# The order of the first and last work in a mixture-of-experts stage of a six-stage kernel

### What is the reference?

```python
x = x + _L0_ffn_ref(_layernorm(x, axis=-1), router_W, router_b, sW1, sb1, sW2, sb2, eW1, eb1, eW2, eb2)
# 15 experts, the three with the largest softmax share for each token, plus one shared expert:
#   y = sum over e of share_e * (relu(xn @ eW1[e] + eb1[e]) @ eW2[e] + eb2[e])   (shared: share 1)
```

### What does the change do?

TensorE sums the hidden layer of expert 0 before the logits, in another order of the three products, so that the low part of x is wanted last. Pair 0's second outputs now follow the first hidden sums of pair 1. The turn of the shares and the product with the second bias come at the end of the stage, around the last outputs, and the adds of that product to X come last of all. ScalarE makes the high part of x earlier, and the exponentials after the first hidden layer. VectorE takes over one split of hidden parts from GpSimd. SyncE loads pair 1 ahead of the 4 MB bias. Nine instead of five filler matmuls run while XNT is made.

```diff
@@ SyncE @@
-                load_bias(c, sync, a["fside"])
-                with sync.Fori(1, E // 2) as i:
+                load_pair(1)
+                load_bias(c, sync, a["fside"])
+                with sync.Fori(2, E // 2) as i:
+                    load_pair(i)
@@ ScalarE @@
+                split_weights(0, 0, 0)
+                act.wait_ge(c.ln_ready, k + 1)
+                act.activation(XS[:, 0, :, :], c.XNT[:, :, :], ACT.Copy).then_inc(x_high, 1)
+                split_weights(0, 0, 1)
+                split_weights(0, 1, 0)
+                split_weights(0, 1, 1)
+                act.wait_ge(small_in, 16 * 5)
+                first_hidden(0)
+                act.wait_ge(maxima, 1)
+                for t in range(T):
+                    act.activation(PR[:, t, :], c.ps[:, 7, t * 16:t * 16 + N], ACT.Exp, bias=MX[:, t:t + 1],
+                                   accum_out=SM[:, t:t + 1]).then_inc(exps, 1)
+                split_weights(1, 0, 0)
+                first_hidden(1)
@@ TensorE @@
-                keep_streaming(c, pe, 5)
-                pe.wait_ge(c.ln_ready, k + 1)
-                pe.wait_ge(small_in, 16 * 5)
+                keep_streaming(c, pe, 9)
...
-                        for n, (w, x) in enumerate(TERMS):
+                        for n, (x, w) in enumerate(TERMS):
+                            if first and n == 2 and j == 0:
+                                pe.wait_ge(x_low, 1)
...
-                pe.wait_ge(x_low, 1)
-                for s in range(2):
-                    hidden_sums(0, s)
-                outputs(0, 0)
-                pe.wait_ge(exps, T)
-                outputs(0, 1)
...
+                pe.wait_ge(x_high, 1)
+                hidden_sums(0, 0, True)
+                route()
+                hidden_sums(0, 1)
+                outputs(0, 0)
                 next_hidden(1, 0)
-                pe.wait_ge(added, T)
+                pe.wait_ge(exps, T)
+                outputs(0, 1)
                 next_hidden(1, 1)
                 next_outputs(1, 0)
...
+                turn_shares()
                 next_outputs(E // 2 - 1, 1)
+                output_bias()
@@ GpSimd @@
-                for s in range(2):
-                    split_hidden(pool, 0, s)
-                with pool.Fori(1, E // 2) as i:
+                split_weight(1, 0, 0)
+                pool.wait_ge(h_low, DC)
+                split_hidden(pool, 0, 1)
+                split_weight(1, 0, 1)
+                split_weights(1, 1)
+                with pool.Fori(2, E // 2) as i:
@@ VectorE @@
+                split_hidden(dve, 0, 0)
                 dve.wait_ge(exps, T)
...
+                dve.wait_ge(h_low, 2 * DC)
+                hidden_low(1, 0)
                 add(0, 0)
                 add(0, 1)
-                hidden_low(1, 0)
                 hidden_low(1, 1)
...
+                dve.wait_ge(cw_turned, 1)
+                dve.tensor_copy(CWT[:, :], c.ps[0:E, 0, :]).then_inc(cw_t, 1)
                 add(E // 2 - 1, 1)
+                dve.wait_ge(b2_done, 1)
+                dve.wait_ge(added, E * T)
+                for t in range(T):
+                    dve.tensor_tensor(c.X[:, t, :], c.X[:, t, :], c.ps[:, 2 + t // 2, t % 2 * D:(t % 2 + 1) * D],
+                                      ALU.add).then_inc(added, 1)
```

More of the change, by code:

```diff
@@ L1680, in _, with load_pair @@
                         load_expert(sync, s, s, raw, what)
-                load_bias(c, sync, a["fside"])
-                with sync.Fori(1, E // 2) as i:
+                def load_pair(i):
                     for layer, (raw, _, what) in enumerate(WEIGHTS):
@@ L1701, in split_weights, with first_hidden @@
                     act.activation(parts[:, s, 0, :, :], raw[:, s, :, :], ACT.Copy).then_inc(w_high, 1)
[L1703 to L1713, removed]
-                for s in range(2):
+                def first_hidden(s):
                     act.wait_ge(hidden, s + 1)
@@ L1743, in experts_out @@
                         split_weights(i + 1, 0, 1)
-                split_weights(1, 0, 0)
                 split_weights(1, 0, 1)
@@ L1754, in _, with route, hidden_sums @@
                 norm_tensor(c, pe, k)
-                keep_streaming(c, pe, 5)
-                pe.wait_ge(c.ln_ready, k + 1)
-                pe.wait_ge(small_in, 16 * 5)
[L1758 to L1765, removed]
+                keep_streaming(c, pe, 9)
+                def route():
+                    pe.wait_ge(small_in, 16 * 5)
+                    for t in range(T):
+                        for i in range(DC):
+                            pe.matmul(c.ps[:, 7, t * 16:t * 16 + N], c.XNT[:, i, t * P:(t + 1) * P], RW[:, i, :],
+                                      start=(i == 0), stop=False)
+                        last = pe.matmul(c.ps[:, 7, t * 16:t * 16 + N], c.ones[0:1, 0:P], RB[:, :],
+                                         start=False, stop=True)
+                    last.then_inc(logits, 1)
+                def hidden_sums(i, s, first=False):
                     pe.wait_ge(w_low, 4 * i + s + 1)
                     for j in range(DC):
-                        for n, (w, x) in enumerate(TERMS):
+                        for n, (x, w) in enumerate(TERMS):
+                            if first and n == 2 and j == 0:
+                                pe.wait_ge(x_low, 1)
                             for m in range(DC):
@@ L1784, in outputs, with turn_shares, output_bias @@
                     last.then_inc(y_done[s], 1)
-                pe.wait_ge(x_low, 1)
-                for s in range(2):
-                    hidden_sums(0, s)
-                outputs(0, 0)
-                pe.wait_ge(exps, T)
-                outputs(0, 1)
[L1793 to L1801, removed]
+                def turn_shares():
+                    pe.wait_ge(cw_ready, 2)
+                    pe.wait_ge(h_low, 4 * (E // 2 - 1) + 2)
+                    for t in range(T):
+                        last = pe.transpose(c.ps[0:E, 0, t * P:(t + 1) * P], CW[:, t, :], c.ident[:, :])
+                    last.then_inc(cw_turned, 1)
+                def output_bias():
+                    pe.wait_ge(cw_t, 1)
+                    pe.wait_ge(h_low, 4 * (E // 2 - 1) + 4)
+                    for t in range(T):
+                        last = pe.matmul(c.ps[:, 2 + t // 2, t % 2 * D:(t % 2 + 1) * D], CWT[:, t * P:(t + 1) * P],
+                                         B2[:, :], start=True, stop=True)
+                    last.then_inc(b2_done, 1)
                 def next_hidden(i, s):
@@ L1806, in next_outputs @@
                 def next_outputs(i, s):
-                    pe.wait_ge(added, (i * 2 + s) * T)
+                    pe.wait_ge(added, (i * 2 + s - 1) * T)
                     outputs(i, s)
+                pe.wait_ge(x_high, 1)
[3 more added lines that the diff above has]
+                outputs(0, 0)
                 next_hidden(1, 0)
-                pe.wait_ge(added, T)
+                pe.wait_ge(exps, T)
+                outputs(0, 1)
                 next_hidden(1, 1)
@@ L1823, in _, with split_weight @@
                 pool.memset(CW[:, :, N:E], 1.0).then_inc(cw_ready, 1)
+                def split_weight(i, layer, s):
+                    raw, parts, _ = WEIGHTS[layer]
+                    pool.wait_ge(w_high, 4 * i + 2 * layer + s + 1)
+                    pool.tensor_tensor(parts[:, s, 1, :, :], raw[:, s, :, :], parts[:, s, 0, :, :].bitcast(F32),
+                                       ALU.subtract).then_inc(w_low, 1)
                 def split_weights(i, layer):
-                    raw, parts, _ = WEIGHTS[layer]
                     for s in range(2):
-                        pool.wait_ge(w_high, 4 * i + 2 * layer + s + 1)
-                        pool.tensor_tensor(parts[:, s, 1, :, :], raw[:, s, :, :], parts[:, s, 0, :, :].bitcast(F32),
-                                           ALU.subtract).then_inc(w_low, 1)
+                        split_weight(i, layer, s)
                 split_weights(0, 0)
                 split_weights(0, 1)
-                for s in range(2):
-                    split_hidden(pool, 0, s)
-                with pool.Fori(1, E // 2) as i:
+                split_weight(1, 0, 0)
[4 more added lines that the diff above has]
+                with pool.Fori(2, E // 2) as i:
                     split_weights(i, 0)
@@ L1869, in _ @@
                                          op0=ALU.is_lt, op1=ALU.mult).then_inc(cw_ready, 1)
[L1870 to L1874, removed]
                 def add(i, s):
                     dve.wait_ge(y_done[s], i + 1)
-                    dve.wait_ge(added, i * (2 * T) + T + s * T)
+                    if isinstance(i, int) and i == s == 0:
+                        dve.wait_ge(cw_ready, 2)
+                    else:
+                        dve.wait_ge(added, i * (2 * T) + s * T)
                     for t in range(T):
```

### Where does the old version spend its time?

One profiled execution on the slowest core, in us unless ns is written; L12 is line 12 of the kernel. 1 busy time (PEld: TensorE's weight loads), 2 busy tenths in 40 slices (PEclk: granted clock), 3 DMA queues, 4 the chain that ended last, 5 costly groups with the idle time before them and its releaser, 6 DMA issues. The chain is left out here.

```text
span 1933.7 us, 44526 instructions
## 1 busy us (share of the span) xinstructions
PE 1852.7 (96%) x17446; PEld 1269.7 (66%) x17446; DVE 1560.6 (81%) x2167; ACT 861.8 (45%) x1205; POOL 932.9 (48%) x444
## 2 busy tenths in 40 slices
PE   7999999999879989999999999999999999999788
PEld 4667666666647869866666666667666666666545
DVE  4666766676877746699999999999999999999884
ACT  3666666666632235433434344444443343434401
POOL 0347655665652034116655575547655665557300
PEclk9999999999989889999999999999999999999889
DMA  3000110000030043000000000120000000000000
GB/s 139 10 15 0 49 66 14 0 14 9 7 143 1 2 150 98 28 9 2 14 14 14 7 6 14 31 84 0 14 14 14 0 14 14 14 0 10 14 37 11
DMA packets 27773, 52.80 MB, mean 27 GB/s; under 512 B 4259, under 2 KB 15284, under 8 KB 27188
## 3 DMA queue, kind: packets, MB, share of 16 engines
q1 hardware_dynamic: 27232, 51.57, 8.2%
q10 hardware_dynamic: 468, 0.16, 0.0%
HBM read 51.20 MB, written 0.52 MB: 27 GB/s over the span
## 5 line engine op out<-in xcount | busy, mean ns | idle before, releaser
L358 POOL TENSOR_TENSOR biased_sums<-biased_sums,biased_scores 128x1024 f32<-128x1024 f32 x216 | 513.0, 2375 | 137.9 <-ACT biased_scores L663 118.5
L729 DVE TENSOR_TENSOR biased_scores<-ps,bias 128x1024 f32<-128x1024 f32 x256 | 310.9, 1214 | 35.2 <-PE ps L446 33.9
L743 DVE TENSOR_TENSOR ps<-ps,biased_scores 128x512 f32<-128x512 f32 x480 | 331.6, 691 | 4.1
L750 DVE TENSOR_TENSOR biased_scores<-biased_scores,ps 128x1024 f32<-128x1024 f32 x256 | 304.8, 1210 | 3.4 <-PE ps L504 2.7
L663 ACT ACTIVATE biased_scores<-biased_scores 128x1024 f32<-128x1024 f32 x256 | 263.0, 1052 | 97.2 <-DVE biased_scores L750 95.1
L358 POOL TENSOR_TENSOR plain_sums<-plain_sums,plain_scores 128x1024 f32<-128x1024 f32 x104 | 246.6, 2372 | 60.5 <-ACT plain_scores L663 50.1
L743 DVE TENSOR_TENSOR ps<-ps,plain_scores 128x512 f32<-128x512 f32 x240 | 167.3, 697 | 118.2 <-ACT plain_scores L646 113.3
L446 PE MATMUL ps<-biased_queries,keys_again 64*128 64x256 f32 x2048 | 257.3, 390 | 3.6 <-DVE biased_scores L729 2.8
L458 PE MATMUL ps<-biased_scores,biased_values 128*64 128x256 f32 x2048 | 245.2, 381 | 3.6 <-ACT biased_scores L663 3.2
L393 PE MATMUL ps<-weights_again,context_again 128*64 128x128 f32 x4096 | 247.9, 274 | 0.0
L393 PEld LDWEIGHTS ps<-weights_again,context_again 128*64 128x64 f32 x4096 | 228.5, 137 | 28.8 <-issue 17.9
(11 more groups left out here) (410 smaller groups left out, 2279.3 us busy)
## 6 DMA issues: line engine op xcount, KB each, us to landing
moe_w<-in_moe_w SPq DMA_DIRECT2D x32, 256.0 KB, 2.7
weights_again<-in_wqkv SPq DMA_DIRECT2D x45, 128.0 KB, 2.2
context<-in_ctx_t SPq DMA_DIRECT2D x4, 1024.0 KB, 6.7
context_again<-in_ctx_t SPq DMA_DIRECT2D x4, 1024.0 KB, 7.4
bias<-in_fside SPq DMA_DIRECT2D x1, 4096.0 KB, 15.7
biased_w_out<-in_w_out SPq DMA_DIRECT2D x16, 256.0 KB, 2.6
context<-in_ctx_t SPq DMA_DIRECT2D x2, 1536.0 KB, 9.2
context_again<-in_ctx_t SPq DMA_DIRECT2D x2, 1536.0 KB, 9.8
```

The lines of the kernel that those rows point to most:

```text
L358: pool.tensor_tensor(both(SUM[:, :, :, :]), both((E[:, 0] if kp == 1 else SUM)[:, :, :, :]), both(E[:, kp, :, :, :]), ALU.add).then_inc(su ...
L729: dve.tensor_tensor(E[:, kp, :, :, :].rearrange("p (h t) n j -> p h t (n j)", h=2), scores_bank(kp).rearrange("p (h t n) -> p h t n", h=2, ...
L743: ins = dve.tensor_tensor(to, highest, E[:, kp, :, n, :], ALU.max)
L750: dve.tensor_tensor(at, at, c.ps[:, LOWER, :].rearrange("p (a j) -> p a j", a=HQ).unsqueeze(2) .to_broadcast([P, HQ, 2, P]), ALU.add).then ...
```

### What were the times without the change?

| | before |
|---|---|
| median of 3 runs | 1935.21 us (1933.25 to 1935.68) |
| profiled execution: time, span | 1935.54 us, 1933.7 us |
| busy: PE, DVE, ACT, POOL | 1852.7, 1560.6, 861.8, 932.9 us |
| stage: first streaming matmul, start of the next stage's matmuls | 685.64 us, 799.55 us |
| XNT ready; high part of x done; low part of x done | 691.39, 694.89, 696.37 us |
| logits: wait of PE ahead, first matmul, end | 1.88 us (for a small load), 693.10 us, 696.7 us |
| routing on VectorE, from the exponentials to the shares | 698.40 to 705.67 us |
| turn of the shares: PE start, busy; copy on DVE; 4 adds of the bias | 712.99 us, 0.60; 0.68; 1.41 us |
| whole bias load: issued, median to landing | 687.40 us, 15.7 us |

### Did it help?

The kernel needs nearly the same time, 0.21% less.

The changed kernel took 1930.76 us (median of 10 runs, 1927.85 to 1932.49) against 1934.96 us for the kernel before (10 runs, 1932.96 to 1938.48): 4.2 us less, a ratio of 0.9979 with a 95% interval of 0.997 to 0.9988, that is 2.3 to 5.8 us. The profiled execution took 1929.69 us, its span is 1927.9 us. Its busy times are PE 1846.8, DVE 1562.4, ACT 862.2 and POOL 931.0 us.

A forecast was written before the change was run, and what follows sets the result against it. TensorE was taken to bound the stage. Start and end changes gave 3.2 us and the clock 1.4 to 2.9, together 4.6 to 6.1, taken as 5.3: 1929.9 us, range 1926.5 to 1933.5.

The forecast's parts named there:

- The loop is bound by TensorE and stays as it is: From pair 2 on, TensorE's matmuls follow without a gap and stay unchanged; only the stage's first 40 us and end can move.
- The wait of 1.78 us for GpSimd's split goes: Ahead of the first outputs: TensorE's 1.78 us wait goes, with the logits and a hidden sum in between.
- The start gains 0.2 us: Stage start: first hidden sums begin near 692.4 instead of logits at 693.10, less some 0.5 us wait: 0.2 us gained.
- The forecast wait for the low part of x: Stage start: the first hidden sums wait some 0.5 us for the low part of x.
- The bias block takes 3.3 us away and costs 2.4 at the end: Second bias: its block of 3.3 us leaves the start; turn, matmuls and adds at the stage's end cost 2.4 us.
- Of three slow stretches one or two remain, 1.4 to 2.9 us gained: TensorE at clock 0.50 behind gaps or thin stretches, 4.4 us in all; one or two of three remain, gaining 1.4 to 2.9.
- its way to a slower kernel: The 4 MB bias delays pair 2's weights, and pauses bring new slow stretches: some 9 us lost, 1939.5 us; slower has chance 0.04.
- VectorE's routing could end late for the first add: At the first add: VectorE's routing could end late, which would cost about 1 us.

### Why was the prediction right in its direction and 1 us too high in its size?

The prediction was 1929.9 us, a gain of 5.3 us; the runs gave 1930.76 and 4.2 us, inside the range of 1926.5 to 1933.5. The interval of the measured gain, 2.3 to 5.8 us, holds the forecast too, so the 1.1 us between them are not clear of noise.

**The main cause.** The kernel got faster because TensorE now has work in the first two pairs while the other engines prepare, and because it no longer stops there for the second bias. TensorE's first outputs of pair 1 start 9.0 us sooner after the stage's start (29.3 against 38.4 us). Two parts carry it. The order of the first work is the one that cannot be missed: with the logits and the exponentials put first again and all else as in the changed kernel, it took 1933.98 us against 1933.95 for the kernel before, and no gain was left that runs can show (ratio 0.9988 to 1.0006). Moving the second bias to the end, done alone in the kernel before, was worth 2.4 us (0.4 to 3.9). The order of the loads alone was worth nothing that runs can show (1934.83 against 1934.26 us). The parts add up to more than the whole. The likely reason is that VectorE now splits the first hidden layer ahead of the routing: with the logits first that layer came late, the routing began 17.4 instead of 15.2 us after the stage's first load, and TensorE waited 2.18 us for the adds behind it. That reason is read from the traces; no run puts VectorE's order back.

**"The loop is bound by TensorE and stays as it is": right.** From the first outputs of pair 1 to the end of the last ones it took 73.6 us before and 73.8 after, of which the turn of the shares is 0.35.

**"The wait of 1.78 us for GpSimd's split goes": right.** No wait stands ahead of the first outputs. The reason given, the logits and a hidden sum in between, was the smaller part. With the logits first again the wait was only 0.47 to 0.49 us, so 1.3 of the 1.8 us went without them. The split took VectorE 1.29 us, where GpSimd had taken 2.50: its move to VectorE explains nearly all of those 1.3 us, and the prediction did not name it.

**"The start gains 0.2 us": right within what a start varies.** TensorE's first useful matmul came 6.95 us after the stage's first load, against 7.51 and 6.46 us in two traces of the kernel before, where it waited 1.88 and 0.84 us for a small load. The forecast wait for the low part of x is there: 12 sums took 3.39 instead of 2.91 us.

**"The bias block takes 3.3 us away and costs 2.4 at the end": right, 2.0 measured.** The way from the last outputs to the next stage grew by 1.7 us (2.0 to 3.7), and the turn added 0.35.

**"Of three slow stretches one or two remain, 1.4 to 2.9 us gained": the step that was mis-sized.** In the changed kernel one remained among the pairs, 1.7 us, so 4.4 less 1.7 is 2.7 us gained there. That is 0.6 us more than the 2.1 that the forecast took. But another slow stretch came into the next stage's start, behind the longer tail. The prediction had it only in its way to a slower kernel and put it at nothing in its sum. From the next stage's first matmul to its first scores it was 13.7 us in the changed kernel, and 13.7 to 14.3 in the four other kernels that have the second bias at the end. In the three traces with the old tail it was 12.8, 12.8 and 13.4. By the means of the two groups that is 1.0 us that the sum lacked. In the pair of traces before and after it is 0.8 us, so the clock gave back 1.9 us in all where 2.1 were taken. The last of the three, 13.4 us, had a slow stretch with the old tail too, so the tail made it more likely or longer and was not its only cause.

**What was taken for fixed and is not.** The three stretches of the trace before were read as costs of three gaps. A second trace of the same kernel had the outputs behind a gap of 1.91 us at full clock (6.02 us) and the next sums at 8.50 us. The sum over the stage hardly moved in these two traces, so the term survived, but the stretch behind this wait may not be read as the price of its gap. The stretch behind the logits was steadier: in all eight traces the hidden sums behind them were slow, 24 in 7.24 to 7.38 us or 12 in 4.61. Of the clock gate the Trainium skill says, in "TensorE: Matmul & The Clock Gate", section "What's actually happening", that its window runs freely and is not reset when a kernel starts, so that the place of the change differs from run to run. The two traces agree in so far as the 48 outputs took 7.50 us in one and 6.02 in the other; that this is the reason no run here shows.

**"VectorE's routing could end late for the first add": no cost here, real close by.** The shares were ready 23.6 us after the stage's first load, and TensorE wanted the first adds at 29.3. With logits and exponentials first they were ready at 27.5, the adds ended late, and TensorE waited 2.18 us.

**What stays open.** In the traces the distance fell by 6.3 us, in the times by 4.2 (2.3 to 5.8). All else in the span took 1806.9 us in the trace before and 1807.4 in the one after, and up to 1814.1 in the other kernels' traces, though its instructions are the same. That spread is larger than the change. Most of the remaining 2 us lie in which executions were traced: the one before took 1935.54 us, 0.6 above its median, and the one after 1929.69, 1.1 below its median, so the traced times fell by 5.85 us. In the traces alone nothing is missing from the forecast of 5.3 us; the 1.1 us are missing only between the medians, and no trace shows where. Not tested at all, each by itself, were VectorE's split and its order, the place of pair 0's second outputs, and the nine filler matmuls.

### What carries over to other kernels?

Give the engine that binds first the work that depends on least, and put work whose result must still pass through other engines ahead of work that fills the time meanwhile: here the logits between two hidden sums, with the exponentials behind the first, were worth 3.2 us by their place, as the other engines stood. Work moved from the start of a stage to an end that the next stage waits for is not free there: the second bias took 3.3 us at the start, cost 2.0 us at the end, and the next stage's start was about 1 us longer in the five traces with the new tail. When a wait goes, see which of several edits took it away: most of the 1.8 us ahead of the first outputs went with a split that moved to a faster engine, and not with the new order. When an edit undoes one engine's order, undo that of the engines that feed it as well, or the run measures their mismatch.

### What did the runs show of the hardware?

VectorE's operations with two inputs in SBUF and GpSimd's splits lengthened each other where they met, by up to the duration of the other. In the kernel before, the four such operations of the routing on 128x900 took 1.09 or 1.10 us each and GpSimd worked on no split meanwhile. In the changed kernel one of them met a split, as its timeline shows:

```profile
700.51 2.15 POOL L1846 TENSOR_TENSOR moe_w_parts<-moe_w,moe_w_parts 128x512 fp32r<-128x512 f32 x1 [4.01 <-ACT moe_w_parts L1704]
...
701.43 2.18 DVE L1887 TENSOR_TENSOR moe_greater<-moe_probs 128x900 f32<-128x900 f32 x1
...
703.65 1.10 DVE L1889 TENSOR_TENSOR moe_equal<-moe_equal,moe_before 128x900 f32<-128x900 f32 x1
```

The split took 2.15 us instead of 1.27 and the comparison 2.18 instead of 1.09; with logits and exponentials first three of the four took 2.07 to 2.19 us and GpSimd's two hidden splits 4.06 instead of 2.50. This agrees with the Trainium skill, "SBUF — State Buffer", section "SBUF: two separate sides": a VectorE operation with two SBUF inputs and a GpSimd operation that reads SBUF hold the shared port by an exclusive lock, so the second waits for the whole of the first.

The granted clock differed between two executions of the same instructions, at the same gaps: 48 outputs took 7.50 us in one and 6.02 us in the other behind waits of 1.78 and 1.91 us.
